# A fused attention and feed-forward block: in the last batch, key and receptance products move ahead of key tile 6, and the output projection becomes one block

### What does this kernel compute?

```python
x = x + layernorm(attention(layernorm(x)))        # x: (8, 1024, 256), 16 heads of 64
x = x + layernorm(ffn(layernorm(x)))

def attention(x):
    q, k, v = (einsum('bsd,hpd->bhsp', x, w) + b for w, b in (q, k, v))
    scores = einsum('bhqp,bhkp->bhqk', q, k) / sqrt(64)
    attn = softmax(scores, axis=2)                # over the queries
    ctx = einsum('bhqk,bhkp->bqhp', attn, v)
    return concat_heads(ctx) @ l_w.T + l_b

def ffn(x):
    x_prev = x shifted by one token, zero at the start
    xr, xk = mu_r * x + (1 - mu_r) * x_prev, mu_k * x + (1 - mu_k) * x_prev
    r = sigmoid(xr @ W_r.T)                       # "receptance"
    k = relu(xk @ W_k.T) ** 2                     # "key"
    return r * (k @ W_v.T)
```

### Which lines change?

Only slots of the last batch are touched. Before, such a slot ran head pairs 0 to 2 of the output projection in its third side work and pairs 3 and 4 in its fourth, then the key and receptance products into the context's banks, the transpose of y, pairs 5 to 7, and the value product. Now the third side work is the key product (into `side[0]`) and the receptance product (into `side[1]`), and the fourth is all eight pairs of the output projection in one block, then the transpose of y into the context's bank, then the value product. What feeds and drains these products moves with them: the token mix on VectorE and its low part on GpSimd come about half a key tile to one key tile earlier, ScalarE's relu and tanh and VectorE's square come inside the slot instead of at its end, and ScalarE's fourth copy of q/k projections splits around the exponentials of key tile 7. The number of matmuls is the same.

```diff
--- before.py
+++ after.py
@@ -207,7 +207,7 @@
         FIRST_QK, FIRST_ROW = (("k", 0), ("q", 0), ("q", 1), ("k", 1)), (1, 0, 2, 1)
         WEIGHT_PIECES = 7 * DC
         V_ORDER = (1, 0)
-        OUT, OUT_LAST = (None, range(4), range(4, PAIRS)), (range(3), range(3, 5), range(5, PAIRS))
+        OUT = (range(4), range(4, PAIRS))
 
         def f_at(n, u):
             return n * 4 + (u + 1)
@@ -319,6 +319,7 @@
         AT_K, AT_R, AT_Y = context[:, 0:D], context[:, HALF:HALF + D], context[:, HALF + D:S]
         AT_OUT, AT_XN, AT_V = side[0][:, 0:D], side[1][:, 0:D], side[1][:, D:2 * D]
         AT_V0, AT_V1 = side[0][:, :], side[1][:, :]
+        LAST_AT_K, LAST_AT_R = side[0][:, 0:D], side[1][:, 0:D]
         AT_QK = (side[1][:, :], side[0][:, :], side[0][:, :], side[1][:, :])
         FIRST_AT_QK = (context[:, halves(0)], context[:, halves(1)], side[1][:, :], side[0][:, :])
         FIRST_AT_XN = score[0][:, 0:D]
@@ -719,11 +720,13 @@
                 scale_v(s.i, s.par, 4)
                 if s.qk:
                     split_qk(s.i + 1, other, 1)
+                if not s.pre:
+                    split_mix(s.i - 10)
                 scale_v(s.i, s.par, 5)
                 if s.qk:
                     split_qk(s.i + 1, other, 2)
 
-                if s.ffn:
+                if s.ffn and s.pre:
                     split_mix(s.i - 10)
                 if s.post:
                     power_x1(s.i - 9)
@@ -844,18 +847,18 @@
                 for h in range(2):
                     exp_head(i, kt, h)
 
-            def ff_relu(n):
+            def ff_relu(n, bank):
                 act.wait_ge(ffk_done, n + 1)
                 act.wait_ge(ka_lo_done, n + 1)
-                act.activation(k_sq[:, :, :], AT_K.rearrange("p (c t) -> p c t", c=DC),
+                act.activation(k_sq[:, :, :], bank.rearrange("p (c t) -> p c t", c=DC),
                                ACT.Relu).then_inc(ff_step, 1)
 
-            def ff_tanh(n, full_bank):
+            def ff_tanh(n, bank, full_bank):
                 act.wait_ge(ffr_done, n + 2)
                 if full_bank:
                     act.wait_ge(y_transposed, n + 3)
                 act.wait_ge(out_dma, n * 16 + 16)
-                act.activation(ff[:, :], AT_R, ACT.Tanh, scale=0.5).then_inc(ff_step, 1)
+                act.activation(ff[:, :], bank, ACT.Tanh, scale=0.5).then_inc(ff_step, 1)
 
             def ff_gate(n):
                 act.wait_ge(ff_step, ff_at(n, "tanh"))
@@ -939,11 +942,16 @@
                 exps_ahead(s, 6)
                 if s.thin:
                     full_qk(s.i + 1, (s.p + 1) % PAIRS, 3)
+                if s.qk and not s.pre:
+                    full_qk(s.i + 1, (s.p + 1) % PAIRS, 3)
                 exps_ahead(s, 7)
-                if s.thin:
+                if s.thin or s.qk and not s.pre:
                     high_qk(s.i + 1, 1 - s.par, 3)
-                else:
+                elif s.pre:
                     split_next(s, 3)
+                if not s.pre:
+                    ff_relu(o, LAST_AT_K)
+                    ff_tanh(o, LAST_AT_R, False)
                 exps_ahead(s, 8)
                 if s.first:
                     act.wait_ge(wv_rows_dma, 128)
@@ -954,15 +962,15 @@
                     high_w(s.i + 2)
                 if s.more:
                     exp_head(s.i + 1, 1, 0)
-                if s.ffn:
-                    ff_relu(o)
+                if s.ffn and s.pre:
+                    ff_relu(o, AT_K)
                 if s.more:
                     exp_head(s.i + 1, 1, 1)
                 if s.thin:
                     high_w(s.i + 2)
                     high_weights(s.p)
-                if s.ffn:
-                    ff_tanh(o, True)
+                if s.ffn and s.pre:
+                    ff_tanh(o, AT_R, True)
                 if s.post:
                     keep_y(s.i - 9, s.p, AT_Y)
                 if s.ffn:
@@ -1226,6 +1234,8 @@
                     post_moments(n)
                 if s.fin:
                     tail_moments(f)
+                if not s.pre:
+                    mix_diff(o)
 
                 max_ahead(s, 4, 0)
                 inverse_ahead(s, 3)
@@ -1234,18 +1244,22 @@
                     tail_out(f, other)
                 if s.post:
                     post_norm(n)
-                if s.ffn:
+                if s.ffn and s.pre:
                     mix_diff(o)
+                if not s.pre:
+                    mix_both(o)
                 inverse_ahead(s, 4)
                 max_ahead(s, 5, 0)
                 max_ahead(s, 5, 1)
-                if s.ffn:
+                if s.ffn and s.pre:
                     mix_both(o)
+                if not s.pre:
+                    mix_high(o)
 
                 max_ahead(s, 6, 0)
                 inverse_ahead(s, 5)
                 max_ahead(s, 6, 1)
-                if s.ffn:
+                if s.ffn and s.pre:
                     mix_high(o)
                 if s.post:
                     post_residual(n, other, x1[:, other, :])
@@ -1267,6 +1281,8 @@
                 if s.thin:
                     in_v(s, V_ORDER[0])
                     in_v(s, V_ORDER[1])
+                if not s.pre:
+                    tail_square(o)
                 if s.xt:
                     in_norm(s.i + 1)
                 inverse_ahead(s, 8)
@@ -1568,7 +1584,12 @@
                         pe.wait_ge(f_done, f_at(s.i + 1, 2))
                     else:
                         pe.wait_ge(post_step, post_at(s.i - 9, "bias"))
-                    project_out(AT_OUT, (s.i - 7) * 32, groups=OUT_LAST[0])
+                    feed_k(s.i - 10, LAST_AT_K)
+                    if s.qk:
+                        pe.wait_ge(f_done, f_at(s.i + 1, 3))
+                    else:
+                        pe.wait_ge(tail_step, tail_at(s.i - 11, "product"))
+                    feed_r(s.i - 10, LAST_AT_R)
 
             def fourth_side(s):
                 if s.xt:
@@ -1581,8 +1602,16 @@
                     pe.wait_ge(xn_step, xn_at(s.i, "v0"))
                 if s.after_thin:
                     pe.wait_ge(weights_split, WEIGHT_PIECES)
+                if not s.pre:
+                    pe.wait_ge(ff_step, ff_at(s.i - 10, "relu"))
+                    project_out(AT_OUT, (s.i - 7) * 32)
+                    pe.wait_ge(c_low_done, s.i + 2)
+                    transpose_y(s.i - 9, AT_Y)
+                    pe.wait_ge(ff_step, ff_at(s.i - 10, "tanh"))
+                    feed_v(s.i - 10, AT_V)
+                    return
                 if s.out:
-                    project_out(AT_OUT, (s.i - 7) * 32, groups=(OUT if s.pre else OUT_LAST)[1])
+                    project_out(AT_OUT, (s.i - 7) * 32, groups=OUT[0])
                 if s.ffn:
                     pe.wait_ge(c_low_done, s.i + 2)
                     feed_k(s.i - 10, AT_K)
@@ -1591,14 +1620,12 @@
                     pe.wait_ge(c_low_done, s.i + 2)
                     transpose_y(s.i - 9, AT_Y)
                 if s.out:
-                    project_out(AT_OUT, (s.i - 7) * 32, groups=(OUT if s.pre else OUT_LAST)[2])
+                    project_out(AT_OUT, (s.i - 7) * 32, groups=OUT[1])
                 if s.ffn:
                     if s.xt:
                         pe.wait_ge(xn_step, xn_at(s.i + 1, "low"))
-                    elif s.qk:
+                    else:
                         pe.wait_ge(f_done, f_at(s.i + 1, 3))
-                    else:
-                        pe.wait_ge(tail_step, tail_at(s.i - 11, "product"))
                     feed_v(s.i - 10, AT_V)
 
             def slot(s):
```

### What does the profiler show before the change?

The page is one execution under the profiler, slowest core; times in us unless marked ns, Lnnn a source line. Parts: engine busy times, 40 slices in busy tenths (PEclk is TensorE's granted clock), DMA queues, the critical chain, the costliest instruction groups (busy, mean ns, idle before and its releaser), DMA issues.

```text
span 2788.9 us, 50989 instructions
## 1 busy us (share of the span) xinstructions
PE 2680.2 (96%) x18056; PEld 1677.8 (60%) x18056; DVE 2027.8 (73%) x3378; ACT 1748.3 (63%) x3055; POOL 939.1 (34%) x1481
## 2 busy tenths in 40 slices
PE   7999989999999999999999999999999999999976
PEld 5455455666666666666666666666666666555566
DVE  5666657777777778777777777777877877676665
ACT  3666656666666666666666666666666666666632
POOL 2222223333333333333333333333333333333334
PEclk9999999999999999999999999999999999999987
DMA  8445445654654554554555555465465455435330
GB/s 218 127 115 136 125 122 157 169 146 122 173 140 136 165 154 130 157 165 131 146 164 140 140 163 145 136 169 157 119 165 165 131 149 150 120 105 142 104 128 20
DMA packets 409503, 393.71 MB, mean 141 GB/s; under 512 B 38944, under 2 KB 365984, under 8 KB 409248
## 3 DMA queue, kind: packets, MB, share of 16 engines
q1 hardware_dynamic: 335248, 350.11, 45.8%
q10 hardware_dynamic: 74000, 40.33, 5.0%
HBM read 140.39 MB, written 108.00 MB: 89 GB/s over the span
## 4 chain that ended last, share of the span: by engine, by line
PE 86%; DVE 5%; DMA 4%; issue 3%; POOL 2%; ACT 1%; SPq 0%; ACTq 0%; POOLq 0%; DVEq 0%
PE context L1434 31%; PE score L1424 25%; PE side L1401 17%; PE side L1370 6%; PE context L1370 5%; DVE neg_max L1069 2%; DMA v_pair<-v_scr 1%; DMA w<-w 1%; DVE c_out L1028 1%; DMA v_scr<-v_out 1%; PE side L1376 1%; POOL w L627 0%; PE context L1449 0%; DMA qk_bias<-in_bqk 0%; PE score L1370 0%
## 5 line engine op out<-in xcount | busy, mean ns | idle before, releaser
L839 ACT ACTIVATE e_ring<-score,neg_max 128x1024 f32<-128x1024 f32 x1024 | 1141.8, 1115 | 761.3 <-DVE neg_max L1069 752.0
L1069 DVE TENSOR_REDUCE neg_max<-score 128x1 f32<-128x1024 f32 x1024 | 1222.1, 1217 | 502.0 <-PE score L1424 501.7
L1434 PE MATMUL context<-e_ring,v_scaled 128*64 128x512 f32 x4096 | 944.7, 603 | 16.6 <-POOL v_scaled L659 16.5
L1424 PE MATMUL score<-q,k_own 64*128 64x512 f32 x3072 | 831.4, 402 | 30.6 <-ACT e_ring L839 30.6
L1424 PE MATMUL score<-q,k_moved 64*128 64x512 f32 x3072 | 828.8, 402 | 2.6 <-ACT e_ring L839 2.0
L1424 PEld LDWEIGHTS score<-q,k_own 64*128 64x128 f32 x3072 | 541.4, 185 | 286.9 <-ACT e_ring L839 226.8
L1434 PEld LDWEIGHTS context<-e_ring,v_scaled 128*64 128x64 f32 x4096 | 273.4, 137 | 554.2 <-issue 490.8
L1424 PEld LDWEIGHTS score<-q,k_moved 64*128 64x128 f32 x3072 | 541.4, 185 | 73.8 <-ACT e_ring L839 12.4
L659 POOL TENSOR_TENSOR v_scaled<-v_pair,e_inv 128x128 f32<-128x128 f32 x512 | 203.1, 401 | 999.0 <-DVE e_inv L1073 955.2
L1401 PE MATMUL side<-xt,w 64*128 64x512 f32 x3024 | 505.9, 389 | 5.4 <-DMA w<-w 3.6
L1401 PEld LDWEIGHTS side<-xt,w 64*128 64x128 f32 x3024 | 391.1, 185 | 67.4 <-DMA w<-w 6.6
(11 more groups left out here) (211 smaller groups left out, 2982.1 us busy)
## 6 DMA issues: line engine op xcount, KB each, us to landing
k_moved<-k_own SPq DMA_DIRECT2D x256, 256.0 KB, 3.6
w<-w SPq DMA_DIRECT2D x126, 320.0 KB, 4.9
v_pair<-v_scr SPq DMA_DIRECT2D x63, 512.0 KB, 5.9
c_scr<-c_out ACTq DMA_DIRECT2D x63, 512.0 KB, 3.5
c_low_scr<-c_out SPq DMA_DIRECT2D x63, 512.0 KB, 3.4
c_in<-c_scr SPq DMA_DIRECT2D x56, 512.0 KB, 3.9
c_in<-c_low_scr SPq DMA_DIRECT2D x56, 512.0 KB, 4.9
v_scr<-v_out SPq DMA_DIRECT2D x104, 256.0 KB, 2.3
```

Source lines behind the costliest of these rows:

```text
L839: act.activation(e_ring[:, (2 * kt + h) % (2 * E_KEYS), :], score[h][:, :], ACT.Exp, bias=neg_max[:, kt % 2, h:h + 1], accum_out=e_sum[:, ...
L1069: dve.reduce_max(neg_max[:, kt % 2, h:h + 1], score[h][:, :], AX.X, negate=True).then_inc(max_done, 1)
L1424: mm = pe.matmul(score[h][:, halves(c)], k[rows, kp, keys], q_tile(qp, par, c)[rows, :], start=term == 0, stop=term == 2)
L1434: mm = pe.matmul(context[head_rows(h), halves(c)], v_scaled[:, kt % E_KEYS, head_rows(h)], e_ring[:, (2 * kt + h) % (2 * E_KEYS), halves(c ...
```

### How long did it take before?

| | |
|---|---|
| median of 3 runs | 2787.92 us (2786.45 to 2791.65) |
| the profiled execution | 2790.74 us, span 2788.9 us |
| busy: PE, DVE, ACT, POOL | 96%, 73%, 63%, 34% |
| TensorE clock granted, mean | 0.984 of full speed |
| last batch, 2380 to 2620 us of the span | PE busy 38.1 of every 40 us, clock 1.00 |
| chain that ended last | PE 86%, DVE 5%, DMA 4% |

### Faster or slower?

Faster: a run takes 0.72% less time than it did.

The changed kernel takes 2767.94 us (median of 4 runs, 2765.29 to 2770.97) against 2788.64 us before (4 runs); the ratio is 0.9928 with a 95% interval of 0.9913 to 0.9942, so it is faster by 16 to 24 us. The profiled execution took 2770.97 us.

A forecast was written before the change was run, and what follows sets the result against it. TensorE was taken to bound the last batch, interrupted by three waits a slot. About 1.8 us for each of seven slots (12.6 us) plus about 2 us in the last slot made 14.6 us less: 2773.5 us, range 2768 to 2781.

The forecast's parts named there:

- Three gaps: TensorE's waits in a last-batch slot: 0.70 us before the scores, 0.85 before the key product, one before the value product.
- the slot's term: Time saved in each of seven last-batch slots by moving matmuls into TensorE's waits: about 1.8 us each, 12.6 us together.
- The scores behind the third side work pushed by 0.1 to 0.2 us: Third side work grows by 0.83 us, fills the 0.70 us gap and starts the scores 0.1 to 0.2 us later.
- The seventh slot, the last slot and the tail: One of seven slots at about 1.8 us, plus about 2 us from earlier projection and tail start in the last slot.
- The strongest way to end slower: Earlier mix delays VectorE's maxima, or relu and tanh delay key tile 0's exponentials: net 1 us a slot, 2796 us; slower 0.04.

### Why was the prediction right in the main, and where its sum was off?

**Main cause of the outcome.** The kernel became faster by 16 to 24 us (ratio 0.9913 to 0.9942) because TensorE hardly stops any more in a slot of the last batch. Such a slot took 40.99 us before and 38.73 us after, with the same matmuls. Two places give it. First, behind the third side work TensorE had waited for the exponentials of key tile 7: nine matmuls added there to the kernel before cost nothing (40.93 us a slot), and the same nine added to the changed kernel cost 0.99 us. That wait is where the change put nine matmuls more than were there. Second, the end of the slot had been a chain over four engines behind the drain of the context: key product, relu, square, high part, low part, value product. The change starts that chain before the drain, and covers the drain itself with projection matmuls.

**Three gaps, each filled by moved work: two were won, the third was not.** The forecast added the printed gaps, 0.70 us before the scores, 0.85 us before the key product, 0.2 us before the value product, and took each as time to be won. The first was won: see the nine matmuls. The other two hang on one chain and can't be won one by one. With the projection alone moved ahead of the drain in the kernel before, the 0.85 us gap was filled and the wait for the value product's low half grew from 0.21 to 1.27 us; a slot took 40.91 us, 0.08 us less. The whole change won the second, and it needed both an early chain and a covered drain: with one pair of the projection ahead of the drain a slot of the changed kernel took 39.85 us, with the square late 39.91 us. Five pairs of eight were cover enough (38.75 us). The third was not won. The forecast said that with the square early the value product would find its operand ready or nearly so; it starts as late as before, 0.35 us behind where it could in a full slot (0.36 us before), because the low part of the square stands behind the split of the next weights in GpSimd's order. Where there are no weights to split, at the end of slot 62, the hold is gone (0.14 us from the transposes to the value product, against 0.49). No run changed that order.

**The size of the slot's term, 1.8 us forecast, 2.26 us measured.** This is the term that was mis-sized. Two stops gave more than their printed gaps, the third gave nothing, and a little came from elsewhere. A printed gap is shorter than what it costs. The profile counts a matmul as busy until it ends, but in a stream the next one starts long before: in the projection block rows show 0.28 us for one, and starts 0.12 us apart. A stop therefore costs its printed idle and the overlap with it. Rows of the kernel before and of the changed one, the same place, measured from start to start:

```profile
2514.36 0.28 PE L1370 MATMUL side<-wl_hi,c_in 128*128 128x256 f32 x1
2515.49 0.33 PE L1370 MATMUL context<-mix_hi,ffn_hi 128*128 128x128 f32 x1 [0.85 <-DVE c_out L1028]
```

```profile
2507.11 0.28 PE L1386 MATMUL side<-wl_hi,c_in 128*128 128x256 f32 x1
2507.23 0.38 PE L1465 MATMUL context<-ident,att 128*128 128x128 f32 x2
```

Before, 1.13 us from the last projection matmul to the next one; without a stop it is 0.12 us, so the stop cost 1.01 us where the row prints 0.85. Behind the third side work it was more: before, the scores started 2506.55 - 2505.57 = 0.98 us after the last matmul, now 2497.35 - 2497.14 = 0.21 us; and the second head's scores started 1.04 us after the first's (2507.59), now 0.83 us (2498.18). That is 0.77 + 0.21 = 0.98 us, where 0.70 was printed. It is also the work that was moved there: the forecast put it at 0.83 us more, having taken the nine matmuls to the modelled end of the last (1.33 us) and the eighteen to the next start (2.16 us); by starts alone the nine take about 1.17 us and the eighteen 2.15. At the value product a start 0.48 us after the last projection matmul, less 0.12, makes 0.36 us before and, as said, 0.35 us now. The two stops that were won sum to 1.99 us of the 2.26. Most of the rest is fewer fresh starts: the first matmul of a projection block holds the next one back for 0.20 to 0.23 us, not 0.12, and a slot has one such block where it had three, about 0.2 us by an estimate from these rows; no run tested it by itself. The Trainium skill (TensorE: Matmul & The Clock Gate, "Step-by-step: what each phase is for") says why: the drain of one matmul overlaps the fill of the next, so that in a stream each costs its columns alone. The trace agrees, with 0.12 us of spacing beside 0.28 us of duration. The busy share misleads in the same way: from 2400 to 2600 us TensorE was busy 38.20 of every 40 us before and 39.90 after, which is 39.1 and 38.6 us for one slot with the same matmuls (38.20 x 40.99 / 40 and 39.90 x 38.73 / 40). The Trainium skill (Perfetto Trace Analysis, "Identifying the Most-Contended Engine") warns that the matmul busy share is a poor measure of how close a kernel is to roofline; here 0.5 us of a slot were hidden in it.

**The scores behind the third side work pushed by 0.1 to 0.2 us: right, and without cost.** Counted from the start of that side work, the first head's scores start 2.03 us later before (2506.55 - 2504.52) and 2.24 us after (2497.35 - 2495.11), so they are pushed by 0.21 us. The second head's start at 3.07 us in both, as they still follow the second exponential of key tile 7, so the push is absorbed there. To the next weighted values it is 2508.48 - 2504.52 = 3.96 us before and 2499.08 - 2495.11 = 3.97 us after, with eighteen matmuls in place of nine.

**The seventh slot, the last slot and the tail: 1.8 + 2 = 3.8 us forecast, 3.6 us measured, the parts not as forecast.** The six periods above hold six of the seven slot ends that the forecast counted; the seventh, slot 62's, lies behind its copy of the context. From there to slot 63's copy it is 0.56 us less, and from there to the end 3.08 us less. The tail was named rightly: it starts with the projection of slot 63. The first bias add behind it comes 7.56 us after the context's copy before (2682.69 - 2675.13) and 3.06 us after it now (2661.47 - 2658.41). With the projection alone moved ahead of the drain, this stretch already shrank from 113.77 to 109.87 us, in one execution, and that kernel's median was 3.4 us lower. The 0.56 us is small because the clock fell once more in that execution. With five pairs ahead, a kernel as fast as the changed one in the full slots, the same stretch was 2.19 us shorter than before (39.99 less 37.80), as much as in a full slot. In rows of windows (start:end, length, busy us by engine, granted clock, DMA share, GB/s), slot 62's copy to slot 63's, first the changed kernel, then the one with five pairs ahead:

```profile
2618.98:2658.41 39.43, 35.54 (x199) 18.47 (x200) 25.15 (x43) 19.01 (x34) 7.78 (x17) 0.91 0.70 242
```

```profile
2619.10:2656.90 37.80, 33.91 (x199) 17.91 (x200) 25.15 (x43) 19.01 (x34) 7.75 (x17) 0.95 0.70 238
```

The same 199 matmuls took 1.63 us longer at a mean clock of 0.91 than at 0.95; sixteen weighted matmuls that take 3.58 us at full clock took 4.45 us there. In stretches of 10 us the clock was 0.83 in two of them, from 2629 and from 2639 us, in the changed kernel, and in one, from 2639 us, with five pairs ahead. That is one execution of each.

**The strongest way to end slower, that the earlier mix delays the maxima or relu and tanh the exponentials: did not happen.** Relu and tanh did go ahead of the exponentials of the next slot's key tile 0. These started 0.33 us after the start of the weighted values of key tiles 6 and 7 before (2508.81 - 2508.48) and 0.54 us after them now (2499.62 - 2499.08), and TensorE, busy with those weighted values for 3.6 us, didn't wait for them. The maxima of key tile 7 still follow the scores (VectorE was idle for 0.93 us before them at 2494.53), and no wait for exponentials is left in slots 57 to 62.

**What is left.** 17.2 us of the 19.8 us between the two profiled executions lie behind slot 56's copy of the context. The rest, 3.06 us ahead of slot 55's copy, is in instructions that both kernels share and is within the spread of executions (slot 55's copy lay between 2344.59 and 2348.32 us over six other kernels); of the 20.7 us between the medians some 3 us may be the same chance, and the interval allows for it. Why the clock fell once more in one last slot than in another stays open.

### What carries over to other kernels?

Before adding up an engine's gaps, follow the chain: two gaps on one dependent chain are one gap, and filling the first only lengthens the second, by almost the same amount here. Test a place for spare time by putting discarded work there: nine extra matmuls were free in one kernel and cost 0.99 us in the other, and that says at once whether the place is full. Look at the order of the engine that feeds a product, too: here the square came about 7 us earlier in the slot (2.09 us ahead of the copy of the context instead of 5.32 us behind it), and its low part still waited, behind the split of the next weights. And size a stop of TensorE from start to start, against the spacing of its stream, not by the idle time printed between a modelled end and the next start.

### What did the runs show of the hardware that was not expected?

- A stop of TensorE cost 0.16 to 0.28 us more than its printed idle (1.01 against 0.85 us, 0.98 against 0.70 us), and a stop of 0.35 us was printed as no wait at all.
- In the changed kernel's last slot, where TensorE stopped twice for 1.9 to 2.0 us, the mean granted clock of the 10 us stretches around the stops was 0.83 (from 2635 to 2637 us it was 0.50, which is 1.2 GHz and not 2.4), while it had been 1.00 (2.4 GHz) through the full slots ahead of it, where TensorE hardly stopped. With five pairs ahead the first of the two stretches had TensorE busy as long (7.98 of 10 us) and a clock of 1.00. A mean of 0.91 instead of 0.95 over that slot went with 1.63 us more.
- The load of 512 KB at the batch's turn (`v_pair`) stood on the chain with 5.02 us in the profiled execution before and 5.46 us in the one after, and the stretch of the chain around it was longer by the same 0.44 us.
